# Finding the owners of expert slots in two passes, with a gather ring of sixteen tiles

## The diff under test

The owners are found in two passes over the same 64 columns. The first pass covers slot tiles 0 to 15 (`FIRST`) and is 32 wide; the second covers the other 55 and is 110 wide. `at_row` now keeps all four lots for both passes, made ahead of the lot's hits. DVE makes the hits of the first pass for all four lots, the hits of the second pass for lots 0 and 1, then the mixing weights, the owners of the first 16 tiles, the hits for lots 2 and 3, the experts' numbers, and last the owners of the other 55 tiles. PE does all 64 products of the first pass (into a bank that the turning of h uses later), then the 64 of the second. POOL begins to gather after the first owners and waits for the second ones ahead of the gather of tile 16. The ring of gathered tiles has 16 buffers instead of 8, so POOL gathers up to 17 tiles ahead; the ring of results keeps 8. The subtraction for the mixing weights moves behind the slot numbers, the rest of them behind two later lots.

```diff
+LOTS = TOPK * NT // LOT
 DEEP = 8
+XDEEP = 16
+FIRST = 16
...
-        at_tile = sb("at_tile", [P, 2, 2 * SLOT_TILES, LOT], BF16)
+        at_first = sb("at_first", [P, LOTS, 2 * FIRST, LOT], BF16)
+        at_later = sb("at_later", [P, 2, 2 * (SLOT_TILES - FIRST), LOT], BF16)
...
-        xg = carve(P, DEEP, D)
+        xg = carve(P, XDEEP, D)
...
-        ps_owner = ps_y[1][:, 0:2 * SLOT_TILES]
+        ps_first = ps_hT_bank[0][:, :, :].rearrange("p c s -> p (c s)")[:, 0:2 * FIRST]
+        ps_later = ps_y[1][:, 0:2 * (SLOT_TILES - FIRST)]
...
                 if token is not None:
+                    if j + XDEEP + 1 == FIRST:
+                        pool.wait_ge(slots_ready, 2)
                     wait(pool, xT_ready, j + 2)
-                    gather((j + DEEP + 1) % DEEP, token)
+                    gather((j + XDEEP + 1) % XDEEP, token)
...
-            dve.tensor_tensor(gap[:], best[:, 1, :], best[:, 0, :], ALU.subtract).then_inc(gap_ready, 1)
-            dve.wait_ge(egap_ready, 1)
-            own.then_wait(dve.tensor_scalar(den[:], egap[:], 1.0, None, ALU.add))
-            own.then_wait(dve.reciprocal(gap[:], den[:]))
-            own.inc(dve.tensor_scalar(w_mix[:, 0, :], gap[:], 0.5, None, ALU.mult))
-            own.inc(dve.scalar_tensor_tensor(w_mix[:, 1, :], egap[:], 0.5, gap[:], ALU.mult, ALU.mult))
             dve.wait_ge(ranks_ready, 1)
...
+            dve.tensor_tensor(gap[:], best[:, 1, :], best[:, 0, :], ALU.subtract).then_inc(gap_ready, 1)
             dve.wait_ge(count_ready, 2)
...
+            def tile_hits(at, lot, j0, j1, ready):
+
+                n, of = j1 - j0, slice(LOT * lot, LOT * (lot + 1))
+                hit, by_tile_no, per_tile = at[:, n:2 * n, :], at[:, 0:n, :], [P, n, LOT]
+                own.then_wait(dve.tensor_tensor(hit, count_lot[:, j0:j1, :], slot_j[:, of].unsqueeze(1).to_broadcast(per_tile), ALU.is_equal))
                 own.then_wait(dve.tensor_tensor(by_tile_no, hit, tile256[:, of].unsqueeze(1).to_broadcast(per_tile), ALU.mult))
+                dve.tensor_scalar(hit, hit, cst("low")[:, LOT * lot // NT:LOT * lot // NT + 1], None, ALU.mult).then_inc(ready, 1)
...
+            def later_hits(lot):
+                wait(dve, later_hot_used, lot - 1)
+                tile_hits(at_later[:, lot % 2, :, :], lot, FIRST, SLOT_TILES, later_hot_ready)
+
+            for lot in range(LOTS):
+                own.inc(dve.tensor_tensor(at_row[:, lot, :, :], count_lot[:], slot_p[:, LOT * lot:LOT * (lot + 1)].unsqueeze(1).to_broadcast([P, P, LOT]),
+                                          ALU.is_equal))
+                tile_hits(at_first[:, lot, :, :], lot, 0, FIRST, first_hot_ready)
+            later_hits(0)
+            later_hits(1)
+            dve.wait_ge(egap_ready, 1)
...             (the four instructions of the mixing weights, as above)
+            dve.wait_ge(first_owned, 1)
+            owners(ps_first, 0, FIRST)
+            later_hits(2)
+            later_hits(3)
...             (the experts' numbers, unchanged)
+            dve.wait_ge(later_owned, 1)
+            owners(ps_later, FIRST, SLOT_TILES)
...
             for i in range(TOPK * NT):
+                lot = i // LOT
+                pe.wait_ge(first_hot_ready, lot + 1)
+                mm = pe.matmul(ps_first, at_row[:, lot, :, i % LOT], at_first[:, lot, :, i % LOT], start=(i == 0), stop=(i == TOPK * NT - 1))
+            mm.then_inc(first_owned, 1)
+            for i in range(TOPK * NT):
+                lot = i // LOT
+                pe.wait_ge(later_hot_ready, lot + 1)
+                mm = pe.matmul(ps_later, at_row[:, lot, :, i % LOT], at_later[:, lot % 2, :, i % LOT], start=(i == 0), stop=(i == TOPK * NT - 1))
                 if i % LOT == LOT - 1:
+                    mm.then_inc(later_hot_used if i < TOPK * NT - 1 else later_owned, 1)
```

More of the change, by code:

```diff
@@ L229, in ffn_phase @@
         tile256 = sb("tile256", [P, TOPK * NT], BF16)
-        at_tile = sb("at_tile", [P, 2, 2 * SLOT_TILES, LOT], BF16)
+        at_first = sb("at_first", [P, LOTS, 2 * FIRST, LOT], BF16)
+        at_later = sb("at_later", [P, 2, 2 * (SLOT_TILES - FIRST), LOT], BF16)
         carved[0] = xnT_at
-        at_row = carve(P, P * LOT).bitcast(BF16).rearrange("p (b s i) -> p b s i", b=2, s=P)
-        assert carved[0] <= after_lgT
-        carved[0] = after_lgT
+        at_row = carve(P, LOTS * P * LOT // 2).bitcast(BF16).rearrange("p (b s i) -> p b s i", b=LOTS, s=P)
+        assert after_lgT <= carved[0]
         empty = sb("empty", [P, SLOT_TILES])
@@ L280, in ffn_phase @@
         hot_ready, ranks_ready = sem("hot_ready"), sem("ranks_ready")
-        one_hot_ready, one_hot_used, owner_ready = sem("one_hot_ready"), sem("one_hot_used"), sem("owner_ready")
+        first_hot_ready, later_hot_ready, later_hot_used = sem("first_hot_ready"), sem("later_hot_ready"), sem("later_hot_used")
+        first_owned, later_owned = sem("first_owned"), sem("later_owned")
         slots_ready, experts_ready = sem("slots_ready"), sem("experts_ready")
-        gathered = [sem(f"gathered{i}") for i in range(DEEP)]
+        gathered = [sem(f"gathered{i}") for i in range(XDEEP)]
         scattered = [sem(f"scattered{i}") for i in range(DEEP)]
@@ L371, in fixed_step @@
             def fixed_step(j):
-                step(j, j % 4, token_i[:, j + DEEP + 1:j + DEEP + 2] if is_tile(j + DEEP + 1) else None, pair_i[:, j - 2:j - 1] if is_tile(j - 2) else None)
-            for j in range(-DEEP - 1, SLOT_TILES + 2):
+                step(j, j % 4, token_i[:, j + XDEEP + 1:j + XDEEP + 2] if is_tile(j + XDEEP + 1) else None, pair_i[:, j - 2:j - 1] if is_tile(j - 2) else None)
+            for j in range(-XDEEP - 1, SLOT_TILES + 2):
                 fixed_step(j)
@@ L450, in _ @@
             own.then_wait(dve.tensor_copy(slot_p[:], slot_pi[:]))
+            dve.tensor_tensor(gap[:], best[:, 1, :], best[:, 0, :], ALU.subtract).then_inc(gap_ready, 1)
             dve.wait_ge(count_ready, 2)
[L453 to L458, removed]
-                own.then_wait(dve.tensor_tensor(by_tile_no, hit, tile256[:, of].unsqueeze(1).to_broadcast(per_tile), ALU.mult))
-                dve.tensor_scalar(hit, hit, cst("low")[:, LOT * lot // NT:LOT * lot // NT + 1], None, ALU.mult).then_inc(one_hot_ready, 1)
-                dve.tensor_tensor(at_row[:, b, :, :], count_lot[:], slot_p[:, of].unsqueeze(1).to_broadcast([P, P, LOT]),
-                                  ALU.is_equal).then_inc(one_hot_ready, 1)
@@ new lines, in owners @@
+            def owners(ps, j0, j1):
+                n, of = j1 - j0, slice(j0, j1)
+                in_tile = ps[:, n:2 * n]
+                own.then_wait(dve.scalar_tensor_tensor(empty[:, of], in_tile, 0.0, cst("past")[:, of], ALU.is_equal, ALU.mult))
+                own.then_wait(dve.scalar_tensor_tensor(low[:, of], in_tile, -1.0, empty[:, of], ALU.add, ALU.add))
+                own.then_wait(dve.tensor_tensor(pair_i[:, of], ps[:, 0:n], low[:, of], ALU.add))
+                dve.tensor_scalar(token_i[:, of], pair_i[:, of], 1, T - 1, ALU.logical_shift_right, ALU.bitwise_and).then_inc(slots_ready, 1)
@@ new lines, in _ @@
+            later_hits(0)
+            later_hits(1)
+            dve.wait_ge(egap_ready, 1)
+            own.then_wait(dve.tensor_scalar(den[:], egap[:], 1.0, None, ALU.add))
+            own.then_wait(dve.reciprocal(gap[:], den[:]))
+            own.inc(dve.tensor_scalar(w_mix[:, 0, :], gap[:], 0.5, None, ALU.mult))
+            own.inc(dve.scalar_tensor_tensor(w_mix[:, 1, :], egap[:], 0.5, gap[:], ALU.mult, ALU.mult))
+            dve.wait_ge(first_owned, 1)
+            owners(ps_first, 0, FIRST)
@@ L624, in _ @@
             for i in range(TOPK * NT):
-                lot, b = i // LOT, i // LOT % 2
-                pe.wait_ge(one_hot_ready, 2 * lot + 2)
-                mm = pe.matmul(ps_owner, at_row[:, b, :, i % LOT], at_tile[:, b, :, i % LOT], start=(i == 0), stop=(i == TOPK * NT - 1))
+                lot = i // LOT
[6 more added lines that the diff above has]
+                mm = pe.matmul(ps_later, at_row[:, lot, :, i % LOT], at_later[:, lot % 2, :, i % LOT], start=(i == 0), stop=(i == TOPK * NT - 1))
                 if i % LOT == LOT - 1:
-                    mm.then_inc(one_hot_used if i < TOPK * NT - 1 else owner_ready, 1)
+                    mm.then_inc(later_hot_used if i < TOPK * NT - 1 else later_owned, 1)
             pe.wait_ge(experts_ready, 1)
@@ L634, in turn_x @@
                 b = u % 2
-                pe.wait_ge(gathered[u], 16 * (j // DEEP + 1))
+                pe.wait_ge(gathered[u], 16 * (j // XDEEP + 1))
                 wait(pe, xlo_ready, j - 1)
@@ L684, in steps @@
                 if is_tile(j + 2):
-                    turn_x(j + 2, (j + 2) % DEEP)
+                    turn_x(j + 2, (j + 2) % XDEEP)
                 if is_tile(j - 2):
```

6 lines of the change are left out of this document (removed).

## The computation

```
x = x + 0.5 * ffn(layernorm(x))
x = x + attention(layernorm(x))      # 16 heads of 16, rotary, causal
x = x + 0.5 * ffn(layernorm(x))      # the same weights as the first ffn

def ffn(x):                          # mixture of 8 experts, F = 176, top 2
    probs = softmax(x @ gate_w.T)
    top_w, sel = top_k(probs, 2); top_w = top_w / sum(top_w)
    out[t] = sum over the two chosen experts e of
             top_w * (silu(x[t] @ w_gate[e]) * (x[t] @ w_up[e])) @ w_down[e]
```

## Where the time went without the edit

| | us |
|---|---|
| median of 3 runs | 1250.35 (1248.92 to 1251.62) |
| the profiled execution | 1251.13 |
| its span in the profile | 1249.4 |
| first FFN: routing and owners, until the first gather | 28 to 99 |
| first FFN: experts, until the last scatter | 99 to 281 |
| projection and attention, output product | 286 to 957 |
| second FFN: routing and owners, until the first gather | 957 to 1028 |
| second FFN: experts, until the last scatter | 1028 to 1210 |
| last mixing loop and store | 1212 to 1249 |

### Profiler output for the unedited kernel

How to read it: one execution, slowest core, us unless ns; L and a number is a source line. 1 busy time by engine, 2 the same in 40 slices (tenths; PEclk the granted TensorE clock), 3 DMA queues, 4 the chain that set the end, 5 groups by cost and what they waited for, 6 DMA issues and landing times. The chain is left out here.

```text
span 1249.4 us, 23740 instructions
## 1 busy us (share of the span) xinstructions
PE 1011.6 (81%) x6870; PEld 638.4 (51%) x6870; DVE 853.0 (68%) x2600; ACT 643.0 (51%) x1318; POOL 586.9 (47%) x756
## 2 busy tenths in 40 slices
PE   1647998973888389999999999999986559999850
PEld 1426997863777123333333333333265328988740
DVE  5684444434999498899899898989357674444437
ACT  1503555543777216676666666666764305555530
POOL 0936777774999302222222222222213907777750
PEclk9957999995999659999999999999988658999975
DMA  6802333334565511111111111110003503333349
GB/s 216 260 0 81 104 105 103 105 103 149 157 176 159 157 60 42 58 57 60 57 57 58 55 52 59 60 38 2 2 2 94 180 5 104 105 102 106 103 138 345
DMA packets 84523, 121.17 MB, mean 97 GB/s; under 512 B 10921, under 2 KB 63921, under 8 KB 81201
## 3 DMA queue, kind: packets, MB, share of 16 engines
q1 hardware_dynamic: 63424, 75.08, 18.9%
q0 software_dynamic: 13632, 37.24, 9.3%
q10 hardware_dynamic: 7344, 7.34, 1.7%
HBM read 75.51 MB, written 43.78 MB: 95 GB/s over the span
## 5 line engine op out<-in xcount | busy, mean ns | idle before, releaser
L1309 ACT ACTIVATE a_probs<-a_ps_s 128x1024 f32<-128x1024 f32 (+3 forms) x384 | 294.3, 813 | 175.2 <-PE a_ps_s L1341 174.0
L1224 POOL TENSOR_SCALAR_AFFINE_SELECT a_probs<-a_probs 128x256 f32<-128x256 f32 x256 | 102.5, 406 | 371.8 <-ACT a_probs L1309 369.1
L1242 DVE CUSTOM_DVE_ANT_0 a_unused<-a_ps_m,const_sb 128x128 bf16<-128x128 f32 (+3 forms) x512 | 234.2, 485 | 29.0 <-PE a_ps_m L1326 19.1
L1326 PE MATMUL a_ps_m<-st_k,st_q 96*128 96x512 bf16 (+3 forms) x768 | 220.5, 346 | 23.9 <-PEq L158 16.6
L1244 DVE TENSOR_REDUCE a_max_a<-a_ps_m 128x1 f32<-128x512 f32 x256 | 175.7, 686 | 14.1 <-PE a_ps_m L1326 13.9
L357 POOL DMA_INDIRECT v_sb<-xn_dram,f_token_i x142 | 137.6, 969 | 97.7 <-DVE f_token_i L468 55.0
L1341 PE MATMUL a_ps_s<-st_q,st_k 98*128 98x512 bf16 (+3 forms) x768 | 181.5, 330 | 1.5 <-ACT a_probs L1309 1.4
L1326 PEld LDWEIGHTS a_ps_m<-st_k,st_q 96*128 96x128 bf16 x768 | 68.1, 98 | 197.1 <-DVE a_max_a L1244 55.7
L492 DVE TENSOR_TENSOR f_h<-f_ps_gu,f_sg 128x176 f32<-128x176 f32 x142 | 48.4, 341 | 173.7 <-ACT f_sg L560 172.6
L1354 PE MATMUL a_ps_ctx<-a_probs,a_v_st 128*32 128x512 f32 (+3 forms) x1536 | 164.5, 500 | 1.3 <-POOL a_probs L1224 0.6
L361 POOL DMA_INDIRECT y_dram<-v_sb,f_pair_i x142 | 140.1, 987 | 43.3 <-issue 37.8
(11 more groups left out here) (183 smaller groups left out, 2013.9 us busy)
## 6 DMA issues: line engine op xcount, KB each, us to landing
xn_dram<-v_sb SPq DMA_DIRECT2D x64, 128.0 KB, 4.0
v_sb<-y_dram SPq DMA_DIRECT2D x32, 256.0 KB, 5.6
st_q<-qk_dram SPq DMA_DIRECT2D x16, 384.0 KB
st_k<-qk_dram SPq DMA_DIRECT2D x16, 384.0 KB
st_q<-y_dram SPq DMA_DIRECT2D x16, 256.0 KB, 3.1
st_k<-y_dram SPq DMA_DIRECT2D x16, 256.0 KB, 3.5
qk_dram<-st_rT_hi SPq DMA_DIRECT2D x16, 256.0 KB, 3.0
qk_dram<-st_rT_mid SPq DMA_DIRECT2D x16, 256.0 KB, 3.4
```

The costliest lines, as they stand in the source:

```text
L1224: pool.affine_select(out=tri, in_=tri, compare_op=ALU.is_ge, fill=zero, base=0, pattern=[[0, 2], [1, P]], channel_multiplier=-1).then_inc( ...
L1242: dve.tensor_tensor_reduce(unused[:, bank, 0:nk], ps, cst("mask")[:, HALF - nk:HALF], 1.0, NEG, ALU.add, ALU.max, at).then_inc(taken, 1)
L1309: act.activation(probs[:, s % 4, :, 0:nq], ps_s[s % 2][:, :, 0:nq], ACT.Exp, scale=float(HD) ** -0.5).then_inc(exp_done, 1)
L1326: pe.matmul(ps_m[bank][:, 0:nk], q_st[b][0:MAX_ROW, h, P * i:P * i + P], k_st[b][0:MAX_ROW, h, k0:k0 + nk], start=True, stop=True).then_in ...
```

## A guess before measuring

POOL's full DMA queue bounds both FFN loops, so the first gather's time counts. Gains 2.7+16.8, less 1.8 and 0.4, plus 0.6, make 17.9 us: 1233.2 profiled, median 1232.4, range 1228 to 1239.5.

## On the chip

Run time went down by 1.5%.

The changed kernel takes 1231.0 us, the median of 4 runs (1230.9 to 1232.4), against 1249.9 for the kernel before, run beside it: a ratio of 0.985 with a 95% interval of 0.983 to 0.987, 18.9 us faster. Timed again later it took 1231.6 (0.985, 0.983 to 0.987). The forecast was 1232.4 within 1228 to 1239.5. The profiled execution took 1232.36 us, its span 1230.5.

The account below looks back on a forecast made before the run.

Parts of the forecast that it names:

- POOL's queue bounds the loop: Both FFN loops: POOL is full from first gather to last scatter, 180.8 us, so the first gather's time counts.
- Mixing weights: Ahead of the totals: moving them out of the chain gains 1.0 us in the first FFN, 1.7 in the second.
- the 5.1 us of the gap in the chain: Between totals and DVE's reading them: 2.3 and 2.8 us earlier, the gain if POOL held no DVE instruction.
- Two passes: Owners' stage: first gather at 13.8 instead of 22.2 us, 8.4 gained in each FFN, 16.8 for both.
- The added wait and the results: POOL's wait ahead of tile 16 costs 0; first result has 4.9 us of room; late results lose 0.2 each FFN.
- the forecast of a tie: Last 20 scatters: PE's results and POOL's scatters come about level; loss 0 to 1 us each FFN, 0.2 taken.
- Gathers beside DVE: First 20 gathers of each FFN: 7 held 0.13 us each by DVE's work, costing 0.9 us each FFN.
- Rival C: First 20 gathers: DVE holds POOL writing descriptors, up to 15 us each FFN, 1260.7 us in all; chance 0.04.
- the cheaper mix: POOL's DMAs in the loops: a cheaper mix of gathers and scatters gains 0.6 us.

Follow-up runs that it names:

- the ring of 8: The changed kernel with XDEEP = 8, so gathers run nine tiles ahead at most; 1238.2 us, ratio 0.990.
- the ring alone: The kernel before, with only the ring of gathered tiles enlarged from 8 to 16; 1252.7 us, ratio 1.0018.
- later hits packed: The changed kernel with later hits laid out so a product's 110 columns are neighbours in memory, rows still 32 bytes apart; 1291.4 us, one run.
- The owners earlier: The changed kernel with the first 16 tiles' owners straight behind lot 0's later hits, ahead of lot 1's and the mixing weights; 1229.4 us, ratio 0.983.

## Looking back

### Why the prediction was right

*POOL's queue bounds the loop.* Right. Loops of 180.55 and 180.94 us against 180.94 and 180.80 before. Where an experiment made POOL wait (3.4 us with the ring of 8, 1.6 with the ring alone), the loop grew by about as much (3.8 and 1.7), and so it did where gathers were held (12.8 and 12.8, later hits packed).

*Mixing weights.* Forecast 1.0 and 1.7 us. From the start of the product's input (66.80 to 76.97, and 67.19 to 76.29) the first FFN gained 1.07; the second 1.74. Both because POOL's weight split held one small DVE instruction, which ended 0.02 to 0.03 us behind it. To count the 5.1 us of the gap in the chain would have been wrong by 2.3.

*Two passes.* Forecast 13.8 us to the first gather, 8.4 gained. Measured 13.86 and 13.78 (76.29 to 90.15), 8.4 gained each. The products are 0.065 us apart, near the 0.060 that a cost by the column gives; the packed version shows that cost at width 110. The Trainium skill (SBUF — State Buffer, "Door 1: The DMA port swizzle"), by which an access that crosses into a new 16-byte line pays a penalty, led to the right choice; the runs give it for the moving operand, 1.87 against 0.84 ns a column, and show none for the stationary one, spaced alike.

*The added wait and the results.* No cost, as forecast. PE turned tile 0 a little earlier than I had; the first result was there 6 us ahead of its scatter instead of 4.9. In the last twenty scatters 0.36 us were lost in one FFN, of 0.2 taken for each. That no more was lost depends on PE's clock, which the forecast of a tie did not name: where it fell near the end, 1.6 us or more were lost.

*Gathers beside DVE.* Forecast 0.9 us each. Measured about 0.3: only the first gather, 1.18 and 1.16, was held noticeably. This is the term that was mis-sized. The owners earlier show that it is real, 0.7 to 1.1 us, when the gathers meet the long instructions. Rival C had the mechanism right and was too high in how many of the 20 gathers meet such an instruction; the later hits packed lost 12.8 us of its 15 with six.

*Not in the prediction:* 1.4 us at the end of the first FFN, which come with the ring of 16, and 0.6 at the end of the second, whose cause stays open: that stretch is 40.7 us with the ring of 8 and 40.0 in the run with 16 buffers and gathers nine ahead. The loops came out 1.8 us better than forecast (0.25 us shorter in sum, where held gathers, the end and the cheaper mix of DMAs were to make them 1.6 longer), and these two steps 2.0 worse. Of the 18.9 measured 1.0 lies in stretches that the change does not touch. That the sum came so near to its 17.9 is therefore in part luck: these misses cancel.

### What to carry to other kernels

When one queue is full for a whole phase, only the time at which it starts counts: find the first thing that it needs, and compute that first. A queue that starts earlier needs buffers for the work that comes before its partner is ready, or the gain is lost again; and the partner, once it is held by the queue, arrives at the end without a lead, so that a few us at a lower clock show. An engine can also lose time inside its instructions, where no table of waits has it: compare their lengths. Where medians differ by less than the scatter of the untouched phases, compare stretches in the traces instead.

### What the runs showed of the hardware

- A moving operand of bf16 that is 32 bytes apart costs PE 1.87 ns a column at the clock of 0.50 and width 110, a packed one 0.84. The same spacing of the stationary operand costs nothing that the products' distance shows.
- DVE writing the packed layout through a spaced view took 4.1 us for 880 elements instead of 0.61 with two inputs, and 2.2 instead of 0.45 with one.
- A DVE cast of 8 numbers took 0.98 us beside a POOL instruction on SBUF; an indirect DMA of POOL took up to 3.82 us instead of 0.95 beside DVE instructions with two inputs in SBUF that took 4.06, 1.93 beside one with one input that took 2.23, up to 1.56 beside instructions of 0.68, and at most 1.04 beside f32 copies of 0.51.
- Sixteen instead of eight gather buffers, each with its semaphore, kept POOL 1.4 us longer at the end of a phase; eight more for the scatters did not.
